# Interleaving the first Walsh-Hadamard stage with the matmuls that produce its input

**Profile.** How to read it: one execution, slowest core, us unless ns; L and a number is a source line. 1 busy time by engine, 2 the same in 40 slices (tenths; PEclk the granted TensorE clock), 3 DMA queues, 4 the chain that set the end, 5 groups by cost and what they waited for, 6 DMA issues and landing times.

```text
span 3984.0 us, 27694 instructions; the slowest of 8 cores (3952.1 to 3984.0 us)
## 1 busy us (share of the span) xinstructions
PE 2112.7 (53%) x9426; PEld 952.0 (24%) x9600; DVE 1187.4 (30%) x3436; ACT 793.1 (20%) x876; POOL 501.9 (13%) x587
## 2 busy tenths in 40 slices
PE   0533530343123412006689998227856999923587
PEld 0211210121011101004334443003323444400233
DVE  1030148613872189681110103230011101134000
ACT  3104211430134111211332221000014222200000
POOL 1000024202420044241000000000000000000000
PEclk9865765666555755558889998558987999955799
DMA  9999995669755990003134332654533443364553
GB/s 139 136 127 131 145 127 73 91 109 127 95 64 90 125 124 0 0 0 69 58 142 154 148 148 106 169 120 175 178 128 118 160 156 148 127 152 95 186 176 131
DMA packets 132362, 472.73 MB, mean 119 GB/s; under 512 B 11392, under 2 KB 93312, under 8 KB 97408
## 3 DMA queue, kind: packets, MB, share of 16 engines
q0 software_dynamic: 41152, 361.90, 44.6%
q1 hardware_dynamic: 49568, 75.50, 6.6%
q10 hardware_dynamic: 41504, 33.56, 3.4%
HBM read 589.55 MB, written 142.61 MB: 184 GB/s over the span
## 4 chain that ended last, share of the span: by engine, by line
PE 46%; DVE 17%; DMA 15%; ACT 8%; another core or an unknown queue 7%; issue 3%; POOL 2%; ACTq 0%; DVEq 0%; POOLq 0%; SPq 0%
PE p L880 11%; PE p L885 11%; PE p L1113 11%; PE p L357 6%; DVE TMP L648 5%; DMA U<-S 4%; DMA S<-U 3%; PE p L775 3%; DMA XBb<-XBAT 3%; DVE U L938 2%; DVE U L1005 2%; DMA WA<-WKT 2%; DVE TMP L659 2%; DMA XBa<-XBAT 2%
## 5 line engine op out<-in xcount | busy, mean ns | idle before, releaser
L648 DVE SCALAR_TENSOR_TENSOR TMP<-QP,KP 128x128 bf16<-128x128 bf16 x1024 | 227.9, 286 | 407.6 <-ACT KP L626 395.5
L906 DVE TENSOR_TENSOR U<-GT,p 128x512 bf16<-128x512 bf16 x128 | 88.1, 688 | 823.5 <-ACT GT L898 823.5
L709 PE MATMUL pT<-IDENTs,SBf 128*128 128x128 bf16 x128 | 15.0, 290 | 597.1 <-POOL SBf L693 597.1
L1113 PE MATMUL p<-WA,U 128*128 128x512 bf16 x1004 | 233.7, 389 | 179.2 <-DMA U<-S 162.4
L898 ACT ACT_TABLE_LOAD x128 | 164.2, 1283 | 655.9 <-PE p L885 655.9
L880 PE MATMUL p<-XNT,WA 128*128 128x512 bf16 x1004 | 232.7, 383 | 15.6 <-DMA W3A<-W3Bd 14.7
L880 PE MATMUL p<-XNT,WB 128*128 128x512 bf16 x1004 | 230.1, 379 | 1.1
L885 PE MATMUL p<-XNT,W3B 128*128 128x512 bf16 x1002 | 230.0, 379 | 1.2
L885 PE MATMUL p<-XNT,W3A 128*128 128x512 bf16 x1004 | 229.8, 379 | 1.1
L1113 PE MATMUL p<-WB,U 128*128 128x512 bf16 x1004 | 224.8, 379 | 6.0 <-DMA WB<-W2Bd 5.0
L1145 DVE TENSOR_TENSOR TMPR<-SBf,GT 128x512 bf16<-128x512 bf16 x32 | 13.6, 425 | 626.8 <-ACT GT L1128 623.9
(11 more groups left out here) (160 smaller groups left out, 2903.4 us busy)
## 6 DMA issues: line engine op xcount, KB each, us to landing
W1Bd<-W1T POOLq DMA_DIRECT2D x32, 1024.0 KB, 96.8
W3Bd<-W3T POOLq DMA_DIRECT2D x32, 1024.0 KB, 69.1
W2Bd<-W2T POOLq DMA_DIRECT2D x32, 1024.0 KB, 88.7
WA<-W1Bd POOLq DMA_DIRECT2D x32, 1024.0 KB, 5.1
W3A<-W3Bd POOLq DMA_DIRECT2D x32, 1024.0 KB, 7.1
WB<-W1Bd POOLq DMA_DIRECT2D x32, 1024.0 KB, 5.1
W3B<-W3Bd POOLq DMA_DIRECT2D x32, 1024.0 KB, 7.3
WA<-W2Bd POOLq DMA_DIRECT2D x32, 1024.0 KB, 5.1
```

The lines of the kernel that those rows point to most:

```text
L648: ins = v.scalar_tensor_tensor(ATMP[:, j * 128:(j + 1) * 128], qsl, 1.0 / 64.0, ksl, op0=ALU.mult, op1=ALU.mult, accum_out=ROWS[:, 96 + h ...
L906: upt[("gate", a_)] = tk.inc(v.tensor_tensor(U[:, a_ * t_chunk:(a_ + 1) * t_chunk], GT[:, (a_ % 2) * 512:(a_ % 2) * 512 + t_chunk], pl_[:, ...
L1113: last = t.matmul(bank[:, :], U[:, a_ * t_chunk + ts * 128: a_ * t_chunk + (ts + 1) * 128], buf[:, al * 1024 + dc * 512: al * 1024 + (dc + ...
```

**Starting point.**

| what | us |
|---|---|
| time before, median of 2 runs | 3983.23 (3979.85 to 3986.61) |
| the profiled execution, own time | 3985.86 |
| its span, slowest core (2) | 3984.0 |
| spans of the 8 cores | 3952.1 to 3984.0 |
| PE, DVE, ACT busy over the span | 2112.7, 1187.4, 793.1 |

**Task.**

```python
up_gate = jnp.einsum('bsd,hd->bsh', x, W1)
up_lin = jnp.einsum('bsd,hd->bsh', x, W3)
hidden = jax.nn.silu(up_gate) * up_lin
hidden = fwht(hidden)                      # along 8192, times 1/sqrt(8192)
out = jnp.einsum('bsh,dh->bsd', hidden, W2)
```

**Change tried.** The H128 products and their copies are moved into the loop that makes U: behind the matmuls of weight group gb stand the products for the two blocks of group gb - 1, in PSUM banks 4 and 5, which the loop does not use. Hop 1 is cut into eight pieces of eight blocks, issued in turn by SyncE and ScalarE as their blocks are done. The last two products and the last piece come behind the loop. In hop 3, SyncE's half waits for the first half of the BLK64 copies and no longer for all; ScalarE's half waits as before. The tokens s1_free and s2_free keep a pass from overwriting S1 or S2 before the pass ahead of it has read them.

```diff
+        def emit_h128(blk, a_):
+            def p6m(t, a_=a_):
+                bank = P[4 + a_ % 2]
+                tk.wait(t, "pe", upt[("gate", a_)], fw.get(("e128", a_ - 2)))
+                ins = t.matmul(bank[:, :t_chunk], H128S[:, :],
+                               U[:, a_ * t_chunk:(a_ + 1) * t_chunk],
+                               start=True, stop=True)
+                fw[("m128", a_)] = tk.inc(ins, "pe")
+            blk.tensor(p6m)
+
+            def p6e(v, a_=a_):
+                bank = P[4 + a_ % 2]
+                tk.wait(v, DVE, tk.tok("dbg"), fw[("m128", a_)])
+                tk.wait(v, DVE, tk.tok("dv"))
+                fw[("e128", a_)] = tk.inc(v.tensor_copy(
+                    U[:, a_ * t_chunk:(a_ + 1) * t_chunk], bank[:, :t_chunk]), "dv")
+            blk.vector(p6e)
+
+        def emit_hop1_piece(blk, g):
+            a0 = g * 8
+            if g % 2 == 0:
+                def p6h1s(sp, a0=a0):
+                    tk.wait(sp, "sp", fw[("e128", a0 + 7)], *s1_free[0])
+                    tk.inc(sp.dma_start(
+                        bass.AP(S1, a0 * t_chunk,
+                                [[64 * t_chunk, 128], [t_chunk, 8], [1, t_chunk]]),
+                        bass.AP(U, a0 * t_chunk,
+                                [[NA * t_chunk, 128], [t_chunk, 8], [1, t_chunk]]),
+                    ), "dh", 16)
+                blk.sync(p6h1s)
...
@@ in the loop over gb, behind the two blocks of the group
+                if h128_inline and gb > 0:
+                    for a_ in (2 * gb - 2, 2 * gb - 1):
+                        emit_h128(blk, a_)
+                    if gb % 4 == 0:
+                        emit_hop1_piece(blk, gb // 4 - 1)
+            if h128_inline:
+                for a_ in (NA - 2, NA - 1):
+                    emit_h128(blk, a_)
+                emit_hop1_piece(blk, 7)
...
@@ behind the loop
-            for a_ in range(NA):
-                def p6m(t, a_=a_):
-                    bank = P[a_ % 4]
-                    tk.wait(t, "pe", upt[("gate", NA - 1)], upt[("silu", NA - 1)])
...
-            def p6h1s(sp):
-                tk.wait(sp, "sp", fw[("e128", NA - 1)])
...
@@ hop 3
             def p6h3s(sp):
-                tk.wait(sp, "sp", fw[("e64", nh64 - 1)])
+                tk.wait(sp, "sp", fw[("e64", nh64 // 2 - 1)], *s2_free[0])
...
             def p6h3a(a):
-                tk.wait(a, ACT, fw[("e64", nh64 - 1)])
+                tk.wait(a, ACT, fw[("e64", nh64 - 1)], *s2_free[0])
```

More of the change, by code:

```diff
@@ L820, in build_program @@
     ffn_prev = []
+    s1_free = [()]
+    s2_free = [()]
     for oc2 in range(n_oc):
@@ L843, in build_program, with p6h1a @@
         GT = f5ctx.enter_context(nc.sbuf_tensor(f"GT_{oc2}", [128, 1024], BF16))
+        h128_inline = not (debug and oc2 == 0)
+        fw = {}
+        hop1_sems = []
+        def emit_h128(blk, a_):
[26 more added lines that the diff above has]
+                blk.sync(p6h1s)
+                hop1_sems.append(tk.tok("dh"))
+            else:
+                def p6h1a(a, a0=a0):
+                    tk.wait(a, ACT, fw[("e128", a0 + 7)], *s1_free[0])
+                    tk.inc(a.dma_start(
+                        bass.AP(S1, a0 * t_chunk,
+                                [[64 * t_chunk, 128], [t_chunk, 8], [1, t_chunk]]),
+                        bass.AP(U, a0 * t_chunk,
+                                [[NA * t_chunk, 128], [t_chunk, 8], [1, t_chunk]]),
+                    ), "dh3", 16)
+                blk.scalar(p6h1a)
+                hop1_sems.append(tk.tok("dh3"))
         with BLK() as blk:
@@ L919, in build_program @@
         with BLK() as blk:
-            fw = {}
-            for a_ in range(NA):
-                def p6m(t, a_=a_):
-                    bank = P[a_ % 4]
-                    tk.wait(t, "pe", upt[("gate", NA - 1)], upt[("silu", NA - 1)])
[L925 to L942, removed]
-            def p6h1s(sp):
-                tk.wait(sp, "sp", fw[("e128", NA - 1)])
[L946 to L964, removed]
+            if not h128_inline:
+                for a_ in range(NA):
+                    emit_h128(blk, a_)
+                for g in range(8):
+                    emit_hop1_piece(blk, g)
             h1 = (tk.tok("dh"), tk.tok("dh3"))
@@ L987, in build_program @@
             fw["hop2"] = (tk.tok("dh"), tk.tok("dh3"))
+            s1_free[0] = fw["hop2"]
             nh64 = (128 * TH) // 512
@@ L1036, in h4piece @@
                 return dst, srcp
+            hop4_p = [None] * 8
             def p6h4s(sp):
@@ L1042, in p6h4s @@
                     tk.inc(sp.dma_start(dst, srcp), "dh", 16)
+                    hop4_p[gg] = tk.tok("dh")
             blk.sync(p6h4s)
@@ L1049, in p6h4a @@
                     tk.inc(a.dma_start(dst, srcp), "dh3", 16)
+                    hop4_p[gg] = tk.tok("dh3")
             blk.scalar(p6h4a)
-            fw["hop4"] = (tk.tok("dh"), tk.tok("dh3"))
+            fw["hop4"] = (hop4_p[6], hop4_p[7])
+            s2_free[0] = fw["hop4"]
         if debug and oc2 == 0:
@@ L1102, in p7t @@
                     def p7t(t, dh_=dh_, gb=gb, buf=buf, sem=sem):
-                        tk.wait(t, "pe", *hop4_tok)
+                        tk.wait(t, "pe", *fw["hop4"])
                         tk.wait(t, "pe", dn[("w", dh_, gb)])
```

**Predicted.** TensorE bounds the up/gate loop, VectorE evictions the H128 stage, and the first store then runs with engines idle. Saving 52 + 15 us in each of two passes takes 3983 to 3849 us, range 3815 to 3885.

**Outcome.** New time over old: 0.9619, so faster.

The changed kernel took 3835.96 us (median), against 3987.15 us for the kernel before in the same session: 151 us less. The ratio of the two is 0.9619, with a 95% interval from 0.9582 to 0.9656. The forecast was 3849, within 3815 to 3885.

A forecast was written before the change was run, and what follows sets the result against it.

The forecast's parts named there:

- What the move costs the loop: Up/gate loop: 64 more matmuls on TensorE at 0.213 us each, about 14 us a pass.
- What binds the H128 stage: H128 products behind the loop: bound by VectorE evictions of 0.69 us each, 51.6 us at a clock of 0.53.
- What remains behind the loop: After the up/gate loop: last pair, about 3 us, and one eighth of the first store, 6 us with latency.
- Saved by these stages: H128 stage and first store, 75.5 us a pass, less loop cost 14 and remainder 9: 52 us saved.
- The early half of the second store: Hop 3, 43.7 us: first half starts some 26 us sooner, remaining half takes about 28; 15 us saved a pass.
- The sum: Both feed-forward passes: 2 x (52 + 15) = 134 us saved, from 3983 to 3849 us.
- The last read: Hop 4, at the end of each pass: among the other hops, claimed to stay as they are.
- The way to no gain: Up/gate loop: store pieces or waits cost 2.1 us more in each of 64 blocks, leaving 3983; within 2%: 0.05.
- the spare time: Up/gate loop: weight load lands in 7.3 us, a block of 64 matmuls lasts 13.6, so 6 us are spare.

**Why the prediction was right, and which terms were off.**

The main cause of the gain is that work which stood alone between two stages now runs in time that the neighbouring stage left unused. The H128 stage (64 products with a Hadamard matrix, each copied back by VectorE) was a chain of copies of 0.69 us, and VectorE was busy for only 43 of the 445 us of the loop ahead of it. With the products and copies moved into the loop, and nothing else changed, the 54.5 us of that stage became 6.0 and the loop grew by 13.5: 35 us in each of two passes. Cutting the first store into pieces took it from 22.4 to 4.0 us without lengthening the loop, another 18. Letting one half of the second store start at the middle of the second stage's copies took what stands behind them from 42.5 to 22.5 us, another 20.

**What the move costs the loop.** The forecast was 14 us a pass, 64 matmuls at 0.213 us. It was 12.8 to 13.5 us: TensorE has no idle time in the loop (busy 457.34 of 457.40 us), so each of the 62 products costs its own time, 0.21 to 0.22 us at a granted clock of 1.00 (2.4 GHz), and no more. The copies cost nothing there. The 0.213 came from a window of core 2 that began about 10 us after that core's first matmul of the loop and took in the last gate; over the whole loop of core 3 a matmul takes 444.6 / 2048 = 0.217 us, which leaves the term at 14.

**What binds the H128 stage.** The forecast named VectorE's copies and not the low clock at which TensorE ran beside them (0.54, nearly all of it at 1.2 GHz). With two idle matmuls added behind each product in the kernel before, the clock rose to 1.00, a product fell from 0.59 to 0.38 us, and the stage still took 54.4 us; the whole kernel stood at 1.0017 (0.9968 to 1.0065) of the time before. The Trainium skill, in "TensorE: Matmul & The Clock Gate", Part 1, says that the throttled clock is the default state and that activity releases it. The run agrees, with 0.54 without the extra matmuls and 1.00 with them. The higher clock was worth nothing in this stage, because another engine set the pace.

**What remains behind the loop.** The forecast was 9 us, 3 for the last pair and 6 for the last eighth of the store, with a latency for which it gave no row. It was 10.0 us: 6.1 and 3.9. The first part was too low because it left out the last SiLU and the last gate (about 2.9 us) and two of the four copies that follow that gate (3.1 us for the four); the second was too high. That the sum of the two came close is luck. The gate's share had stood behind the loop before as well (54.5 us from the loop's end to the store, where the forecast counted 51.6), so leaving it out on both sides nearly cancels. Saved by these stages: 54.5 + 22.8 - 6.1 - 3.9 - 12.8 = 54.5 us a pass, against 52 forecast.

**The early half of the second store: the term that was off.** The forecast was 15 us a pass, on the estimate that the half left behind would take 28 us, since one queue alone need not fill the DMA engines. That was the step that was mis-sized: it took 22.5 us, and the term was 20. ScalarE's queue alone moved 186 GB/s at a DMA share of 0.86, and SyncE's alone, for the early half, 193 GB/s at 0.90 (in the 20 us after its start); the two together had moved 196 GB/s at 0.89. One queue kept the 16 DMA engines as busy as two, so half of the bytes took little more than half of the time (21.4). The Trainium skill has this in "DMA: Bandwidth & Descriptors", under "Issuing engines are not separate DMA queues": transfers started by different engines run on the same 16 DMA engines, and starting them from several saves only the time of issuing. This trace agrees, with 186 and 193 GB/s for one queue against 196 for two.

**The sum.** The forecast was 67 us a pass, 134 in all. On core 3 the two passes lost 78 us each, 156 in all, while its span fell by 150: the part ahead of the feed-forward passes, which the change does not touch, ended 11 us later in that execution, and about 5 us more fell away between and behind the passes. The difference from the forecast, 11 us a pass, is the second store (5 to 7), the first stages (about 3) and the last read (2 to 4), less the first read, which took 1 to 2 us longer, for which no run shows a cause. The last read's part is scatter: on cores 0 to 3 its median was 33.3 us after the change, 33.1 with the early half of the second store taken back, and 32.5 in the kernel before with only idle matmuls added, against 36.3 without them. The second store and the first stages, 8 to 10 us a pass, are about the 17 us by which the measured gain of 151 us exceeds the forecast.

**The way to no gain** would have been that the store pieces or the new waits stall the large matmuls. The loop was as long with the pieces as without them (457.5 and 458.1 us). On core 3 a weight load landed up to 1.3 us later than before (8.7 against 7.4), which used part of the spare time that the forecast put at 6 us, and TensorE did not wait for it.

**Where the time lies now.** The second half of the transform still stands alone: 44 us for the first read, 52 for the BLK64 products, which are again followed by 64 copies of 0.69 us (44.3 us of VectorE's time), 22.5 for the half store that is left, and 33 for the last read.

**What to carry to other kernels.**

Where a stage is bound by an engine that the stage ahead leaves idle, and it can work block by block, move it into that stage's loop: it then costs only what it takes on the engine that binds the loop, here 13 us for 54. Before giving credit to a clock or a queue, ask what the next thing in the chain waits for: a faster matmul behind a copy that takes longer gains nothing. For a store that keeps the DMA engines busy behind a stage that leaves them idle, start part of it as early as its data allow; here the gain was that part's share of the bytes (20 us of 42.5 for half of them), and either queue alone reached nearly the rate of both.

**What was not expected of the hardware.**

One queue alone kept the DMA engines as busy as two: 186 GB/s at a share of 0.86 and 193 at 0.90, against 196 at 0.89 with both. A busy share does not tell the rate, though: before the change the first store moved 368 GB/s at a share of 0.88, in 288 packets, and the second 196 at 0.89, in some 16,400 packets of about 512 bytes. And 31 pairs of matmuls with another weight tile, put between long runs of matmuls, cost no visible switching: 12.8 to 13.5 us for 62, 0.21 to 0.22 us each, where a matmul of the same size inside the long runs takes 3.45 us per 16, or 0.216.
